# Issuing the feed-forward weight loads one group per block instead of all at the start

**Trace summary.** One profiled execution on the slowest core, in us unless ns is written; L12 is line 12 of the kernel. 1 busy time (PEld: TensorE's weight loads), 2 busy tenths in 40 slices (PEclk: granted clock), 3 DMA queues, 4 the chain that ended last, 5 costly groups with the idle time before them and its releaser, 6 DMA issues.

```text
span 1803.6 us, 32607 instructions; the slowest of 8 cores (1786.8 to 1803.6 us)
## 1 busy us (share of the span) xinstructions
PE 1587.1 (88%) x12000; PEld 1117.0 (62%) x12000; DVE 602.7 (33%) x1295; ACT 486.3 (27%) x1033; POOL 117.5 (7%) x218
## 2 busy tenths in 40 slices
PE   1364199999997589999999999999999999999998
PEld 0122044444443268878788787887887877878787
DVE  4120134422421442433424334334343342433400
ACT  0011033233332141331413314224132241331411
POOL 2000000000000010110101101101011010110100
PEclk7667599999999689999999999999999999999999
DMA  9999822022000314362453524534436245352453
GB/s 144 165 163 109 96 47 47 24 48 47 13 23 13 129 48 135 137 221 95 153 192 121 180 100 148 199 142 152 142 129 222 95 153 184 121 188 94 141 210 118
DMA packets 90007, 220.25 MB, mean 122 GB/s; under 512 B 4592, under 2 KB 70128, under 8 KB 72192
## 3 DMA queue, kind: packets, MB, share of 16 engines
q0 software_dynamic: 21072, 100.70, 23.9%
q1 hardware_dynamic: 68784, 117.48, 19.7%
HBM read 226.58 MB, written 33.55 MB: 144 GB/s over the span
## 4 chain that ended last, share of the span: by engine, by line
PE 63%; ACT 1%; issue 1%; DVE 1%; DMA 0%; DVEq 0%; ACTq 0%; SPq 0%
PE PB L708 25%; PE PB L674 24%; PE PB L604 7%; PE PB L552 2%; PE PB L536 2%; PE PB L554 1%; PE PB L513 1%; PE PB L455 1%; PE PB L508 1%; ACT hT L684 1%; DMA qb<-qsc 0%; ACT msq L422 0%; ACT PB L650 0%; PE PB L580 0%; DVE zrow L443 0%
## 5 line engine op out<-in xcount | busy, mean ns | idle before, releaser
L674 PE MATMUL PB<-ln,w_sb 128*128 128x256 bf16 x4096 | 459.7, 272 | 9.6 <-ACT hT L684 9.1
L708 PE MATMUL PB<-hT,w2t 128*128 128x256 bf16 x4096 | 449.7, 273 | 3.2 <-ACT hT L684 2.1
L708 PEld LDWEIGHTS PB<-hT,w2t 128*128 128x128 bf16 x4096 | 399.6, 98 | 53.3 <-issue 7.3
L674 PEld LDWEIGHTS PB<-ln,w_sb 128*128 128x128 bf16 x4096 | 370.3, 97 | 93.4 <-issue 18.0
L684 ACT ACTIVATE hT<-PB,b1c_sb 128x256 bf16<-128x256 f32 x512 | 241.5, 474 | 269.4 <-PE PB L674 268.5
L333 PE MATMUL PAkv<-wqkv_sb,lnx 128*128 128x512 bf16 x1024 | 225.3, 383 | 0.0
L716 DVE SCALAR_TENSOR_TENSOR outb<-PB,b2c_sb,x 128x256 f32<-128x256 f32 x128 | 61.9, 483 | 384.3 <-PE PB L708 384.3
L333 PEld LDWEIGHTS PAkv<-wqkv_sb,lnx 128*128 128x128 bf16 x1024 | 100.3, 98 | 127.5 <-issue 9.9
L566 ACT ACTIVATE zbcs<-PB 128x256 f32<-128x256 f32 x128 | 49.0, 384 | 456.2 <-PE PB L554 447.5
L278 PE MATMUL PAq<-lnx,wqkv_sb 128*128 128x512 bf16 x512 | 127.1, 410 | 37.4 <-ACT qout L286 37.4
L604 PE MATMUL PB<-attnT,wproj_sb 128*128 128x256 bf16 x1024 | 136.7, 300 | 1.4 <-DVE attnT L572 0.9
(11 more groups left out here) (92 smaller groups left out, 834.5 us busy)
## 6 DMA issues: line engine op xcount, KB each, us to landing
w2t<-w2bf SPq DMA_DIRECT2D x64, 1024.0 KB, 7.7
w2t<-w2bf POOLq DMA_DIRECT2D x64, 1024.0 KB, 6.2
x<-xT SPq DMA_DIRECT2D x16, 1024.0 KB, 11.0
outT<-outb SPq DMA_DIRECT2D x16, 1024.0 KB, 5.3
xa<-xT POOLq DMA_DIRECT2D x8, 1024.0 KB, 13.5
w_sb<-w POOLq DMA_DIRECT2D x1, 8192.0 KB, 112.1
w2bf<-w2r POOLq DMA_DIRECT2D x8, 1024.0 KB, 166.5
qsc<-qout SPq DMA_DIRECT2D x64, 128.0 KB, 1.8
```

The source lines that it names most:

```text
L674: f1_mm = nc.tensor.matmul(PB[w % 2][:, 0:NB], w1_sb[:, c, w * 128:(w + 1) * 128], ln2[:, bb % 2, c, :], start=(c == 0), stop=(c == CK - 1))
L708: f2_mm = nc.tensor.matmul(PB[2 + d % 2][:, 0:NB], w2t[:, d % 4, w, :], hT[:, w, :], start=(w == 0), stop=(w == WK - 1))
```

**Old kernel.**

- measured time: 1809.71 and 1934.43 us in two runs
- the profiled execution, its own time: 1804.7 us
- its span on the slowest core: 1803.6 us
- TensorE matmuls busy over the span: 1587.1 us (88%)
- TensorE matmuls busy from 160 to 200 us: 0 us
- DMA engines' busy share from 40 to 120 us: 1.02 to 1.05
- w1 load, issue to landing: 112.1 us
- w2 conversions (8), issue to landing, median: 166.5 us
- xa loads (8), issue to landing, median: 13.5 us
- one block of stage A later on (from 273.24 to 325.13 us): 51.9 us

**Computes.**

```python
x = x + attn(layernorm(x), w_qkv, w_proj, b_proj)
x = x + relu(layernorm(x) @ w1 + b1) @ w2 + b2

def attn(x, w_qkv, w_proj, b_proj):           # 16 heads of 64
    q, k, v = split(x @ w_qkv.T)              # as b h d n
    q, k = relu(q), relu(k)
    z = 1 / (einsum('bhd,bhdn->bhn', k.sum(-1), q) + eps)
    context = einsum('bhdn,bhen->bhde', v, k)
    out = einsum('bhde,bhen->bhdn', context, q) * z[:, :, None, :]
    return out.transpose(0, 3, 1, 2).reshape(B, N, C) @ w_proj.T + b_proj
```

**Change tried.** Before, w1, wproj and the eight w2 conversions are issued right behind the first two xa loads. After, they are issued by a function that iteration i of stage A calls just behind its xa load: w1 in iteration 1, wproj in iteration 2, and two w2 conversions in each of the iterations 3 to 6.

```diff
             s_xa[1].inc(nc.gpsimd.dma_start(xa[:, 1, :, :], xT_r[:, :, NB_A:2 * NB_A]), 16)
-            s_w1.inc(nc.gpsimd.dma_start(w1_sb[:, :, :], w1_r), 16)
-            s_wp.inc(nc.gpsimd.dma_start(wproj_sb[:, :, :], wprojT_r), 16)
-            for d in range(CK):
-                s_w2pc.inc(nc.gpsimd.dma_start(
-                    w2bf.ap()[d * 128:(d + 1) * 128, :, :],
-                    w2r_h.ap()[d * 128:(d + 1) * 128, :, :]), 16)
+
+            def emit_wloads(i):
+                if i == 1:
+                    s_w1.inc(nc.gpsimd.dma_start(w1_sb[:, :, :], w1_r), 16)
+                elif i == 2:
+                    s_wp.inc(nc.gpsimd.dma_start(wproj_sb[:, :, :], wprojT_r), 16)
+                elif 3 <= i <= 6:
+                    for d in range(2 * (i - 3), 2 * (i - 2)):
+                        s_w2pc.inc(nc.gpsimd.dma_start(
+                            w2bf.ap()[d * 128:(d + 1) * 128, :, :],
+                            w2r_h.ap()[d * 128:(d + 1) * 128, :, :]), 16)
...
                     s_xa[(i + 1) % 2].inc(nc.gpsimd.dma_start(
                         xa[:, (i + 1) % 2, :, :], xT_r[:, :, (i + 1) * NB_A:(i + 2) * NB_A]), 16)
+                if i >= 1:
+                    emit_wloads(i)
```

**Outcome.** Faster: a run takes 3.0% less time than it did.

| | before | after |
|---|---|---|
| median time | 1810.7 us (8 runs) | 1755.93 us (9 runs, 1750.58 to 1758.81) |
| ratio, 95% interval | | 0.9695 [0.968, 0.971] |
| span of the profiled execution, slowest core | 1803.6 us (core 7) | 1752.9 us (core 0) |
| block 2's statistics begin, mean of 8 cores | 214.6 us | 157.7 us |
| stage A ends (first copy out of the context sums), mean of 8 cores | 577.9 us | 523.2 us |

Runs with one half of the chip at a lower clock are left out of the ratio. Stage A is shorter by 577.9 - 523.2 = 54.7 us. Stage B moves by 1.4 us, less than the cores of one execution differ (1211 to 1229 us in the two profiles), so the gain is in stage A.

A forecast was written before the change was run, and what follows sets the result against it. The prediction took transfers on GpSimd's queue to set the pace in stage A. 1809.7 us less the 60.3 us wait, less about 1 us of slow TensorE clock, gave 1748 us, range 1728 to 1785 us.

The forecast's parts named there:

- the queue serves in order: GpSimd's queue, stage A: xa block 2, put ahead of w1, should land near 75 us, long before 155 us.
- the wait lies wholly on the path: Stage A, TensorE before block 2's statistics: the 60.27 us wait for xa block 2 goes entirely.
- putting block 2 ahead of w1: GpSimd's queue, stage A: xa block 2 ahead of w1 lands some 10 to 15 us after block 1; no bytes removed.
- two pieces of w2 would be done before the next q stores begin: Stage A, later blocks: loads issued just after normalization, during long k and v matmuls; two w2 pieces should finish before q stores.
- the waits of block 0 remain as they are: Stage A, block 0: q stores still run beside w1, and ScalarE's 43.1 us of waiting for them remains.
- About 1 us for the slow clock behind the wait: Stage A, after TensorE's idle time: about 1 us of slow TensorE clock is saved as well.
- stage B does not change: Stage B: claimed unchanged, with no gain or loss in the forecast sum.
- The way to the slower side: Stage A: spread loads meet q stores of five further blocks, each paying 43.1 us; 215 us more, 1963 us; slower: chance 0.03.

**Why the prediction was right, and which terms were off.**

The main cause of the gain: before, the load of the third block of x (block 2, counted from 0) stood in GpSimd's queue behind w1, wproj and eight conversions of w2, and TensorE waited 61.2 us for it (mean of the eight cores); after, it lands before TensorE asks for it. Block 2's statistics begin at 157.7 instead of 214.6 us. What made room for that at little cost is the spreading of the conversions: with the conversions alone spread, and w1 and wproj put back at the start, the kernel took 1751.1 us, no worse than the whole change (1755.9 us). The time was forecast as 1748 us and the mechanism held; two costs that the forecast put at nothing, 4.3 and 5.7 us of stage A, stand against the missing gain of some 7 us.

- That the queue serves in order, and that the wait lies wholly on the path: right. In three further arrangements of the same loads, the loads of x landed at 136.7, 146.3 and 225.2 us, where the lengths of what stood ahead had given 142, 145 and 225 us. In none did TensorE wait for block 2. The Trainium skill, "DMA: Bandwidth & Descriptors", section "Two DMAs through the same engine are not ordered", says that within one queue of one DMA engine transfers start in order; the landings agree.
- That putting block 2 ahead of w1 is what does it: too narrow. w1 need not move at all: with w1 and wproj ahead of it block 2 still landed at 136.7 us, well before TensorE asked for it near 155 us. And the place in the queue is not sufficient. With everything issued in one burst right behind block 2's load, the kernel took 1796.8 us: the wait was gone, and 47 us came back as q stores (block results that ScalarE must see stored before it can reuse their buffers) held up by the conversions. With w1 and wproj moved and the conversions left at the start it took 1796.4 us, for the same reason one block earlier. Before the change, the conversions had run while TensorE waited anyway, so their price to q stores was hidden.
- That two pieces of w2 would be done before the next q stores begin: this step failed. The first two were issued at 194.5 us, such pieces landed 15 to 30 us after issue, and the q stores of the next block began near 219 us. ScalarE's waits for q stores in the blocks after block 0 came to 16.9 us. With each pair of conversions held until the block's q had been copied out by ScalarE these fell to 1.6 us, and stage A was 5.7 us shorter. The whole time was 1754.3 against 1755.9 us, so that it falls by as much is not shown: stage B took 1228.0 us there against 1220.0 us, at a lower granted clock.
- That the waits of block 0 remain as they are: right in kind, short in size. They remain, and block 2's statistics begin 4.3 us later than TensorE was ready for them before, and 3.4 us later than with w1 put back at the start. The trace shows where: behind block 2's load w1 lands at 122 to 124 us, against 115 to 118 us from the start, and TensorE waits for the q stores once more at the end of block 0's q, by 3.3 to 4.7 us on every core. That the later end of w1 is the cause fits these rows; no run tests it by itself.
- About 1 us for the slow clock behind the wait: low. The block behind it took 55.5 us, beginning at the granted clock of 0.50 (1.2 GHz) at which TensorE had idled; an undisturbed block takes 52.6 us, which is 2.9 us more. Some 2 us of this is the clock: from the start of the statistics to the start of q it took 4.6 us there and 2.7 us in the next block. The rest is no more than undisturbed blocks differ (51.7 to 53.4 us).
- That stage B does not change: right, 1218.6 and 1220.0 us.

The sum from the runs: 61.2 us of wait, less 4.3 us by which the statistics begin later than TensorE was ready before, is 56.9 us. The rest of stage A took 363.3 us before and takes 359.8 us with the conversions clear of q, which is 3.5 us more, some 2 us of it the clock; the conversions that meet q take 5.7 us back. That is 54.7 us, the shortening of stage A.

The way to the slower side, that each of five further blocks pays 43.1 us to the spread loads, had a real mechanism. Its price comes near what a block paid that met all eight conversions (44 to 47 us), but by luck: 43.1 us was ScalarE's wait beside w1, not TensorE's loss beside conversions. Its condition did not hold: the spread pieces are two per block and mostly done when q comes, and all of them together cost 5.7 us of stage A.

**What to carry to other kernels.**

On one queue, a load that the compute waits for lands only behind all that was issued ahead of it: add up how long that takes, compare the landing with the time of need, and move only as much as that asks for. Before moving bulk transfers, look at what small transfers run in the stretch to which they go; here putting the urgent load first and all the bulk right behind it gained only 0.9%, and the full 3% came once most of the conversions ran beside long matmuls and not beside small stores. Idle time may be hiding a transfer's price, which shows when the idle time is taken away.

**What the runs showed of the hardware that was not expected.**

A store of 128 KB on the other DMA queue landed after 1.9 us undisturbed, 5.7 us beside x and wproj loads, 14.7 us beside w1's load and 49.7 to 61.0 us beside the memory-to-memory conversions. The last two cases ran at about the same busy share of the DMA engines (0.91 to 1.0 for the software queue). The order follows the size of the other queue's packets: 1.9 KB, 8 KB and 22 KB. Beside w1 and beside the conversions the two queues advanced by about one packet each in turn (863 and 959 packets, 169 and 143), and such turns account for the store times within some 20%: an engine was busy for 0.8 us with a packet of w1 and for 3.2 us with one of a conversion, the two stores in flight put 16 packets on each engine, and 16 turns make an estimated 13 and 51 us. Beside the 1.9 KB packets the turns were not one to one (499 packets against 234 of the stores, from 208.5 to 215 us in the run with only w1 and wproj moved). The 22 KB packets differ from the others also in going from memory to memory; no run separates their size from that.
